# Holding back every other load until the first x has landed

**Profiler page.** How to read it: one execution, slowest core, us unless ns; L and a number is a source line. 1 busy time by engine, 2 the same in 40 slices (tenths; PEclk the granted TensorE clock), 3 DMA queues, 4 the chain that set the end, 5 groups by cost and what they waited for, 6 DMA issues and landing times.

```text
span 106.5 us, 1781 instructions; the slowest of 8 cores (105.0 to 106.5 us)
## 1 busy us (share of the span) xinstructions
PE 98.2 (92%) x562; PEld 80.7 (76%) x562; DVE 80.4 (76%) x222; ACT 62.2 (58%) x112; POOL 54.9 (52%) x65
## 2 busy tenths in 40 slices
PE   2975999999999999999999999999999999999960
PEld 2965899999999987886878889888757526557750
DVE  0006799657998999987799959777968769999960
ACT  5004686965469805908686266999999321685200
POOL 5003100239979999944987895597000202269800
PEclk9999999999999999999999999999999999999998
DMA  0999999899999300000000000000000000000254
GB/s 8 145 102 171 422 392 301 180 252 391 215 262 385 129 12 0 0 0 0 9 0 0 0 3 0 0 3 0 6 0 0 0 0 0 0 0 0 105 194 101
DMA packets 2601, 10.08 MB, mean 95 GB/s; under 512 B 416, under 2 KB 672, under 8 KB 1952
## 3 DMA queue, kind: packets, MB, share of 16 engines
q1 hardware_dynamic: 2592, 9.97, 32.9%
HBM read 8.92 MB, written 1.05 MB: 94 GB/s over the span
## 4 chain that ended last, share of the span: by engine, by line
PE 75%; DVE 9%; DMA 7%; issue 3%; POOL 2%; ACT 0%; DVEq 0%; POOLq 0%
DMA x<-x_dram 7%; PE tree L901 7%; PE bank L812 4%; PE bank L791 4%; PE bank L820 4%; PE bank L814 3%; PE bank L790 3%; PE bank L789 3%; PE tree L863 3%; PE bank L892 3%; POOL r L391 2%; PE bank L754 2%; DVE both_lo L1349 2%; PE tree L743 2%; PE bank L743 2%
## 5 line engine op out<-in xcount | busy, mean ns | idle before, releaser
L1090 DVE BATCH_NORM_STATS2 small<-x 128x6 f32<-128x512 f32 x8 | 5.3, 682 | 8.5 <-DMA x<-x_dram 8.4
L698 PE MATMUL tree<-avg 128*128 128x128 f32 x42 | 7.6, 352 | 3.8 <-POOL centre L298 2.1
L316 POOL TENSOR_TENSOR small<-small,minus_half 128x2 f32<-128x2 f32 x5 | 4.4, 872 | 11.9 <-DVE small L1096 10.9
L698 PEld LDWEIGHTS tree<-avg 128*128 128x128 f32 x42 | 7.0, 260 | 4.2 <-POOL centre L298 2.1
L359 POOL TENSOR_TENSOR small<-small,minus_half 128x1 f32<-128x1 f32 x2 | 1.1, 556 | 15.2 <-DVE small L1330 15.2
L901 PE MATMUL tree<-pt,gx 128*128 128x512 f32 x16 | 7.6, 598 | 0.0
L391 POOL TENSOR_TENSOR r<-x,lt 128x512 f32<-128x512 f32 x4 | 5.5, 1390 | 2.2 <-DVE lt L1158 2.2
L812 PE MATMUL bank<-wo_hi,both_hi 128*128 128x512 f32 x16 | 6.6, 411 | 0.0
L791 PE MATMUL bank<-both_lo,wr_hi 128*128 128x512 f32 x16 | 6.4, 399 | 0.0
L814 PE MATMUL bank<-wo_lo,both_hi 128*128 128x512 f32 x16 | 6.3, 395 | 0.0
L790 PE MATMUL bank<-both_hi,wr_lo 128*128 128x512 f32 x16 | 6.3, 394 | 0.0
(11 more groups left out here) (223 smaller groups left out, 341.5 us busy)
## 6 DMA issues: line engine op xcount, KB each, us to landing
x<-x_dram SPq DMA_DIRECT2D x2, 512.0 KB, 10.8
raw_a<-wf_dram SPq DMA_DIRECT2D x2, 512.0 KB, 10.7
raw_b<-wc_dram SPq DMA_DIRECT2D x1, 1024.0 KB, 13.1
prob<-wr_dram SPq DMA_DIRECT2D x1, 1024.0 KB, 14.5
ctx<-ctx_dram SPq DMA_DIRECT2D x2, 512.0 KB, 16.0
raw_a<-wo_dram SPq DMA_DIRECT2D x1, 1024.0 KB, 12.2
raw_b<-wq_dram SPq DMA_DIRECT2D x1, 1024.0 KB, 16.8
lt<-lt_dram SPq DMA_DIRECT2D x1, 1024.0 KB, 19.7
```

The source lines that it names most:

```text
L698: pe.matmul(theta_bank(1)[:, 0:P], avg[:, :], avg[:, :], start=True, stop=True)
L1090: dve.bn_stats(B[b].raw[:, s, 0:6], B[b].x[:, s, :]).then_inc(done[b].raw, 1)
```

**Old kernel.**

| | before |
|---|---|
| median of 3 runs | 108.49 us |
| the profiled execution, its own time | 108.36 us |
| its span on the slowest core | 106.5 us |
| TensorE matmul busy | 98.2 us (92%) |
| VectorE busy | 80.4 us (76%) |
| ScalarE busy | 62.2 us (58%) |
| GpSimd busy | 54.9 us (52%) |
| moved by DMA | 10.08 MB |
| chain that ended last | TensorE 75%, VectorE 9%, DMA of x 7% |
| mean granted TensorE clock, 8 cores | 0.995 to 1.000 |

**Reference program.**

```python
x = x + attn(layernorm(x), Wr, Wf, Wc, Wo, ln_scale)
x = x + xattn(layernorm(x), ctx, ...)   # softmax attention over a latent of 128, layer norm, relu, projection
x = x + ffn(layernorm(x), weight, ...)  # one product with a ternary-quantized weight

# attn
r, f, c = silu(x @ Wr), sigmoid(x @ Wf), silu(x @ Wc)
h = associative_scan(h[t] = f[t] * h[t-1] + (1 - f[t]) * c[t])
return r * rmsnorm(h, ln_scale) @ Wo
```

**Change tried.** SyncE waits for the semaphore of the first x before it issues the next load. The order of the loads, and everything on the other engines, stays as it is.

```diff
             load_x(0)
+            sp.wait_ge(x_here[0], 16)
             load_w(F, 0)
             load_w(F, 1)
             load_w(C, 0)
             load_x(1)
             load_w(R, 0)
```

**After the run.** Change in run time: +2.4%.

The changed kernel takes 111.02 us (six runs, 110.75 to 111.32) beside 108.63 us for the kernel before on the same chip (six runs, 108.38 to 109.53): a ratio of 1.024, with a 95% interval of 1.021 to 1.026. It is 2.4 us slower.

The account below looks back on a forecast made before the run. The prediction took transfers to bound the start and TensorE everything after 12.5 us. Wf landing at 12.4 us starts the gate 0.4 us later: 108.49 + 0.4 = 108.9 us, range 107.2 to 110.9.

Parts of the forecast that it names:

- a late landing of Wf: Before the first gate matmul: Wf, issued at 6.1 us, lands at 12.4; that matmul starts at 12.9 us, 0.4 later.
- x lands earlier: At the kernel's start: x alone lands at about 6.0 us instead of 8.38, 2.4 us earlier.
- Wf takes 6.3 us from its issue: After x: the first half of Wf, issued at 6.1 us, needs an estimated 6.3 us to land.
- the forecast's other side: If crowding causes the low early rate: x at 4.5 us, Wf by 9.5, kernel 106.8; over 1% faster given 0.22.
- A shift at 12.5 us reaches the end almost whole: From the first gate matmul at 12.51 us: its shift reaches the end almost whole, if the weights keep up.
- The queue stands empty for about 1.7 us: Between x and the weights: the load queue is empty about 1.7 us, then Wf and Wc crowd each other.
- The warm-up bounds the gain: Before the transposes: warm-up and triggered matmuls allow a start at 9.6 us instead of 11.27, gaining at most 1.7.
- Wc has slack: Before the candidate matmuls: Wc has about 0.7 us of slack, lands 0.7 to 1 us later, adds at most 0.3.

Follow-up runs that it names:

- the second trace of the changed kernel: The changed kernel, unaltered, run again on another chip: 114.23 us beside 111.94 us for the kernel before, ratio 1.026.

**Why the prediction was right or wrong.**

The prediction was 108.9 us, no change to slightly slower, with 110.9 us as the upper end; measured were 111.02 us. The main cause of the slowdown is that Wf is held back too: on the slowest core it is issued at 7.0 us instead of 1.2, lands at 13.7 us instead of ahead of 11.5, and TensorE's first gate matmul starts 1.74 us later. Behind the gap the granted clock then falls to half, and the gate takes 1.64 us longer, about 1.5 of it by the clock; 0.7 us came back at the end. With the wait moved behind the two loads of Wf, and all the rest still held, the kernel was as fast as before (ratio 0.992, 0.982 to 1.003), on a chip where the full change gave 1.026 (1.011 to 1.042).

The forecast had this mechanism, a late landing of Wf, and failed in two terms of its sum. It had the first gate matmul at 12.9 us, and it came at 14.25, 1.35 us later. And it had nothing for what TensorE's wait does to its clock, which was about 1.5 us. Either of them alone would have kept the sum under the upper end of 110.9 us; both, less the 0.7 us that came back, make it about 111.0.

Point by point:

- **x lands earlier: right in kind, too large for the slowest core.** The prediction had x at 6.0 us on all cores, 2.4 us earlier. Five cores had it at 4.9 to 5.5 us, three at 6.8 to 7.0. On the slowest core the gain was 1.4 us, and what was released by that landing was late by the 1.0 us that it missed.
- **Wf takes 6.3 us from its issue: near in size on the slowest core (6.65 us), but joined to the wrong start.** In part that was luck: the figure was given without a working, and on the other seven cores it was 4.2 to 6.1 us. It was added to an issue at 6.1 us, for a landing at 12.4; the real start was 7.0, the landing 13.7. That is the landing term that was mis-sized: about 0.9 us by x, 0.35 us by Wf's own time.
- **The step that failed as a model: one core stood for eight.** From 9 to 12 us the slowest core got 164 to 188 GB/s while its pair mate, whose x had landed 1.55 us earlier, got 422 to 451. Before the change the split was uneven too (172 to 270 beside 369 to 418 for the same two cores), but the transfers of both ran from 1.2 us on, so Wf was there by 11.5 us on every core, and the spans of the cores lay within 1.5 us; now half the cores gained up to 1.4 us against their own span of before and the other half lost up to 3.5 us, and the time is that of the last. For the early half the forecast's other side came nearly true: x at 4.9 to 5.5 us and Wf cast at 9.7 to 10.5 us on the four of them (forecast there 4.5 and 9.5). The Trainium skill says under "HBM Reference", Specifications, that the two cores of a domain share its bandwidth, a lone core measuring about 425 GB/s and each of two about 358. The traces agree with the sharing as far as one core's high rate went with its mate's low one in all four pairs. The figures they don't bear out: over 420 GB/s went to a core whose mate was loading too, and cores 0 and 1 moved 397 and 434 GB/s together from 11 to 12 us.
- **The term left out: the clock.** The prediction reckoned a later start and nothing for TensorE's wait. That wait was 3.28 us, and behind it the granted clock went to 0.50 (1.2 GHz). The forget gate took 7.50 us instead of 5.86, and 6.01 on a core that waited for Wf and kept its clock. With matmuls put into the gap, on another chip, the clock did not fall to half, and the gate took 6.1 us on the two late cores; the whole time did not fall there (114.07 us, changed kernel 114.23), and on one of the two the clock went to 0.81 earlier instead. "TensorE: Matmul & The Clock Gate" of the Trainium skill describes, under "What's actually happening", such a gate with the same two levels, closing on an idle TensorE. This trace agrees in the levels and in that TensorE had stood idle before; the fall itself shows 1.5 us after it had gone back to work.
- **A shift at 12.5 us reaches the end almost whole: right.** From the first matmul behind the forget gate (that of the candidate gate) to the last addition both kernels took 85.21 us on their slowest cores. 0.7 us came back behind that, where the last stores landed sooner.
- **The queue stands empty for about 1.7 us: right from the landing of x on (about 1.5 us), too short as a whole.** On the slowest core traffic had all but stopped at 5 us, when only 37 KB of x were missing, x landed at 7.0 us, and traffic picked up at about 8.5 us. In the four microseconds from 5 to 9 us it moved 70 KB, before 999 KB. With Wf released at 3.7 us instead, while x was still moving, it was cast by 11.0 us on all cores, as before, and the kernel took 114.96 us beside 114.69 for the kernel before on that chip.
- **The warm-up bounds the gain, and Wc has slack: neither came to matter** on the slowest core. Its transposes began at 9.9 us (forecast 9.6), but the gate waited for Wf until 14.25 us; Wc was there at 17.4 us and used at 21.75.
- **Waiting for one's own x is the root of the spread: this was my first theory after the result, and it fell.** With one release near 6.3 us on nearly all cores, whatever their x did, the kernel took 117.1 us beside 114.7 for the kernel before: the loss needs no link to x. Nor does the uneven split need a head start: with Wf issued at 6.30 us on both cores of a pair it was cast 1.2 to 1.6 us apart. Why the one core is served first is open, and how the 1.74 us of the late start divide between the empty queue and this split was not separated.

**What to carry to other kernels.**

A wait between two transfers puts the second one's whole way, from issue to landing, behind the landing of the first. Before placing it, ask when the held data is needed and what the queue does meanwhile: here x came 1.4 us earlier on the slowest core, and Wf, issued 5.8 us later, came over 2 us later. Hold back only loads that are needed late; the first weights go behind the first input at once, and if an order is to be enforced, release the second while the first still moves: that cost nothing measurable here.

Judge a change at the start of a kernel by the core that will be last after it, which need not be the one that was last before (core 2 before, core 7 after). And add the clock to every new gap of TensorE: here its fall added about 1.5 us to a start that was 1.7 us late.

**What the runs showed of the hardware that was not expected.**

- For some microseconds the split between two cores of a pair is far from even: 422, 426 and 451 GB/s beside 164, 164 and 188. In the second trace of the changed kernel all four pairs did the same, in one of them 418, 438 and 397 beside 205, 164 and 152. There the core that had issued first got more. But it also happens without a head start: 393, 418 and 369 beside 172, 225 and 270 in the kernel before, with both cores' loads issued by 1.2 us.
- The length of TensorE's gap alone does not tell whether the clock falls. In the changed kernel it fell with gaps of 1.93 and 3.28 us and stayed at 1.00 with gaps of 2.04 and 2.21 us; in its second trace it fell with gaps of 2.86, 3.32 and 3.48 us and stayed at 1.00 with one of 2.88 us. With Wf released at 3.7 us it fell with a gap of 1.81 us. Nor does it fall at a fixed place: on the slowest core of the changed kernel at about 15.8 us, 1.5 us after TensorE had gone back to work, and on core 5 of the second trace at about 13.3 us, 0.6 us before it did, where the gate then took 8.46 us.
- The tail of a transfer can be much later than its bulk: on core 7 x had all but 37 KB by 5 us and landed at 7.0 us, with no other load issued by that core.
- A clock that was spared early can be lost later. On a chip that granted 0.81 under load, the core whose clock had fallen (0.60 from 14 to 18 us) had 1.00 from 20 to 25 us, and the one whose gap was filled had 0.81 there: 1.4 us won in the gate, 1.1 us of it lost behind it. The Trainium skill, under "Seeing it yourself" of "TensorE: Matmul & The Clock Gate", tells of a limiter at 13/16 once three cores of a die run dense matmuls. On the two chips of the experiments the level of 0.81 is seen; on the chip of the first comparison, with all eight cores as dense, neither trace shows it.
